# Key weights loaded later and in halves, x tiles loaded earlier, and small shifts in the start of the FFN

## What was changed

The key weights, before eight transfers of 128x1024 issued by GpSimd after the norms of tiles 4 to 11, become eight pieces of columns 0 to 511 (two each after the DMA transpositions of tiles 11 to 14 have landed) and eight of columns 512 to 1023 (after that of tile 15); the keys wait for the second half at j = 4. Tile 7 of x waits for value piece 5 in place of 7, tile 13 for nothing, tile 14 is behind the issue of transposition 10, and transpositions 11 to 15 follow the x loads. VectorE copies transposed tile 5 ahead of the statistics of tile 7, and attends tile 15 after one more drain. In the first FFN block the products 3 and the rails swap, T4 is made in one go, and the loads of the second unit's weights are issued after the last norm.

```diff
--- before.py
+++ after.py
@@ -106,7 +106,7 @@
     d_x = [sem("d_x%d" % q) for q in range(NT)]
     d_wva = [sem("d_wva%d" % c) for c in range(NCH)]
     d_wvb = [sem("d_wvb%d" % c) for c in range(NCH)]
-    d_wk = sem("d_wk")
+    d_wka, d_wkb = sem("d_wka"), sem("d_wkb")
     d_ab = sem("d_ab")
     d_wlo = [sem("d_wlo0"), sem("d_wlo1")]
     d_whi = [sem("d_whi0"), sem("d_whi1")]
@@ -189,11 +189,11 @@
             if q == 6:
                 e.wait_ge(d_wvb[3], 16)
             if q == 7:
-                e.wait_ge(d_wvb[7], 16)
-            if q >= 13:
-                s_norm_transpose(e, q - 3)
+                e.wait_ge(d_wvb[5], 16)
+            if q == 14:
+                s_norm_transpose(e, 10)
             e.dma_start(out=x_t[:, q, :], in_=x_h[q * 128:(q + 1) * 128, :]).then_inc(d_x[q], 16)
-        for q in range(13, NT):
+        for q in range(11, NT):
             s_norm_transpose(e, q)
         for q in range(NT + 5):
             if q < NT:
@@ -253,9 +253,14 @@
             e.wait_ge(a_xl, q + 1)
             e.tensor_scalar(out=x_t[:, q, :], in0=x_t[:, q, :], scalar1=t1s[:, q:q + 1],
                             scalar2=nmr[:, q:q + 1], op0=ALU.mult, op1=ALU.add).then_inc(g_t1, 1)
-            if 4 <= q < 12:
-                e.dma_start(out=wk_bf[:, q - 4, :],
-                            in_=wkT_h[(q - 4) * 128:(q - 3) * 128, :]).then_inc(d_wk, 16)
+            if q >= 11:
+                e.wait_ge(d_l1[q], 16)
+                if q < 15:
+                    g_load_wka(e, 2 * q - 22)
+                    g_load_wka(e, 2 * q - 21)
+        for c in range(NCH):
+            e.dma_start(out=wk_bf[:, c, 512:1024],
+                        in_=wkT_h[c * 128:(c + 1) * 128, 512:1024]).then_inc(d_wkb, 16)
         e.wait_ge(p_vmm, NV)
         e.dma_start(out=abA[:].rearrange("p c h k -> p (c h k)"), in_=abp_h[0:128, :]).then_inc(d_ab, 16)
         e.dma_start(out=abB[:].rearrange("p c h k -> p (c h k)"), in_=abp_h[128:256, :]).then_inc(d_ab, 16)
@@ -267,17 +272,14 @@
                 e.wait_ge(p_smm, NS[NT])
                 g_load_whi(e, 0)
                 g_T1(e, 0)
+            g_norm2(e, q)
             if q == 15:
-                e.wait_ge(p_pv, NT)
                 g_load_wlo(e, 1)
                 g_load_whi(e, 1)
-            g_norm2(e, q)
             if q == 13:
                 g_T3(e, 0)
                 e.wait_ge(v_T, 1)
-                g_diff(e, T4[0], B21(0), T2[0], 0, 2)
-            if q == 14:
-                g_diff(e, T4[0], B21(0), T2[0], 2, 4).then_inc(g_T, 1)
+                g_T4(e, 0)
         for Bk in range(NB - 4):
             u, b = Bk // 4 + 1, Bk % 4
             if b == 0 and u > 1:
@@ -305,6 +307,10 @@
         e.tensor_tensor(out=x_t[:, 15, 512:1024], in0=x_t[:, 15, 512:1024], in1=U[:, 7, :],
                         op=ALU.add).then_inc(g_fin, 1)
 
+    def g_load_wka(e, c):
+        e.dma_start(out=wk_bf[:, c, 0:512],
+                    in_=wkT_h[c * 128:(c + 1) * 128, 0:512]).then_inc(d_wka, 16)
+
     def g_norm2(e, q):
         e.wait_ge(v_aggr2, q + 1)
         e.tensor_tensor(out=tmpln[:, q:q + 1], in0=mv[:, q, 1:2], in1=ceps[:], op=ALU.add).then_inc(g_n2, 1)
@@ -333,8 +339,8 @@
             e.dma_start(out=whi[u % 2][:, i, :],
                         in_=wc_h[zc * 128:(zc + 1) * 128, :]).then_inc(d_whi[u % 2], 16)
 
-    def g_diff(e, out, a, b, z0=0, z1=4):
-        for z in range(z0, z1):
+    def g_diff(e, out, a, b):
+        for z in range(4):
             i = e.tensor_tensor(out=out[:, z, :], in0=a[:, z, :], in1=b[:, z, :], op=ALU.subtract)
         return i
 
@@ -355,7 +361,8 @@
 
     def g_T4(e, u):
         i = u % 2
-        e.wait_ge(g_T, gT(u, 3))
+        if u > 0:
+            e.wait_ge(g_T, gT(u, 3))
         g_diff(e, T4[i], B21(i), T2[i]).then_inc(g_T, 1)
 
 
@@ -418,8 +425,10 @@
             for c in range(NCH):
                 for eh in range(2):
                     t_values(e, q, c, eh)
-        e.wait_ge(d_wk, 16 * NCH)
+        e.wait_ge(d_wka, 16 * NCH)
         for j in range(NCH):
+            if j == 4:
+                e.wait_ge(d_wkb, 16 * NCH)
             if j == 1:
                 e.wait_ge(v_ve, NV)
             if j >= 2:
@@ -453,9 +462,9 @@
                     t_rails(e, 3, 4)
                 t_p7(e, Bk, j)
                 t_p6(e, Bk, j)
+                t_p3(e, Bk, j)
                 if Bk == 0 and j == 0:
                     t_rails(e, 2, 4)
-                t_p3(e, Bk, j)
                 if 1 <= Bk < NB - 1 and j == 0:
                     t_rails(e, 2 * Bk + 3, 4)
                 t_p2(e, Bk, j)
@@ -662,10 +671,11 @@
         v_norm1(e, 6)
         for q in range(4):
             v_half_out(e, q, 1)
-        v_norm1(e, 7)
         for q in range(5, NT):
             if q < NP:
                 v_norm_out(e, q)
+            if q == 5:
+                v_norm1(e, 7)
             if q >= 6:
                 v_values_out(e, q - 2)
             if q + 3 < NT:
@@ -692,9 +702,9 @@
                 v_drain(e, pi, 1, 0, x_t[:, tt, 0:512])
                 if 1 <= Bk < NB - 1 and j == 1:
                     v_S1(e, Bk + 1)
+                v_drain(e, pi, 2, 1, x_t[:, tt + 8, 512:1024])
                 if pi == 0:
                     v_attend(e, NT - 1)
-                v_drain(e, pi, 2, 1, x_t[:, tt + 8, 512:1024])
                 if 1 <= Bk < NB - 1 and j == 1:
                     v_S2(e, Bk + 1)
                 if Bk == 0 and j == 1:
```

## The computation

```python
# x: (8, 2048, 1024) f32; W: (2048, 1024); rails and w_cproj of an FFN with 4 heads, hidden size 16384
def layernorm(x): return (x - mean(x)) / sqrt(var(x) + 1e-5)
xl = layernorm(x)
kv = xl @ W.T;  K, V = kv[..., :1024], kv[..., 1024:]
attn = softmax(causal(xl @ K.T))            # the normed input itself is the query
x = x + (xl + attn @ V)
xl = layernorm(x)
z = block_diagonal(rail_maker, rail_up_proj) applied to xl      # 4 heads, 64 rails of 16
x = x + gelu(z) @ w_cproj.T                 # 16384 -> 1024, most of the arithmetic
```

## Where the time went without the edit

| what | value |
|---|---|
| median of 3 runs | 1098.97 us |
| the profiled execution | 1098.79 us |
| its span (core 0, the slowest) | 1097.1 us |
| spans of the other cores | 1090.3 to 1095.8 us |
| TensorE matmuls busy | 1073.0 us, 98% |
| VectorE, ScalarE, GpSimd busy | 72%, 41%, 42% |
| TensorE's waits over 0 to 300 us | ScalarE xlroll 10.0 us, VectorE xl_fm 5.4 us, GpSimd T 1.0 us |
| granted clock on core 0, 20 to 40 / 40 to 60 / 60 to 80 us | 0.97 / 0.86 / 1.00 |

### Profiler output for the unedited kernel

The page is one execution under the profiler, slowest core; times in us unless marked ns, Lnnn a source line. Parts: engine busy times, 40 slices in busy tenths (PEclk is TensorE's granted clock), DMA queues, the critical chain, the costliest instruction groups (busy, mean ns, idle before and its releaser), DMA issues.

```text
span 1097.1 us, 17525 instructions; the slowest of 8 cores (1090.3 to 1097.1 us)
## 1 busy us (share of the span) xinstructions
PE 1073.0 (98%) x5312; PEld 465.6 (42%) x5312; DVE 794.4 (72%) x1254; ACT 455.3 (41%) x540; POOL 463.5 (42%) x520
## 2 busy tenths in 40 slices
PE   5899999999999999999999999999999999999997
PEld 2444444443444444444444444444444444444443
DVE  4650256548877877888777778787778778887786
ACT  4533321113444444444444444444444444444442
POOL 5420022339445362616262625343443526162655
PEclk9899999999999999999999999999999999999999
DMA  9864024466340404040404132231404040404024
GB/s 188 200 131 77 9 45 74 79 110 97 61 77 1 78 1 77 1 78 1 77 3 76 19 59 38 41 57 22 77 2 78 1 77 1 78 1 78 1 116 192
DMA packets 68167, 67.98 MB, mean 62 GB/s; under 512 B 44144, under 2 KB 46192, under 8 KB 67824
## 3 DMA queue, kind: packets, MB, share of 16 engines
q0 software_dynamic: 22176, 39.86, 22.6%
q1 hardware_dynamic: 45904, 27.01, 9.9%
HBM read 88.08 MB, written 8.39 MB: 88 GB/s over the span
## 4 chain that ended last, share of the span: by engine, by line
PE 92%; POOL 3%; DMA 3%; issue 1%; DVE 1%; ACT 0%; DVEq 0%; POOLq 0%; ACTq 0%; SPq 0%
PE PS L570 71%; PE PS L496 5%; PE PS L511 5%; PE PS L562 4%; PE PS L483 4%; PE PS L538 3%; DMA wv_bf<-wvT 2%; POOL T L338 1%; DMA x_t<-x 1%; POOL wlo L338 0%; POOL wv_bf L242 0%; POOL wv_bf L245 0%; PE PS L526 0%; POOL whi L333 0%; POOL rstd L312 0%
## 5 line engine op out<-in xcount | busy, mean ns | idle before, releaser
L740 DVE TENSOR_TENSOR x_t<-PS,x_t 128x512 f32<-128x512 f32 x640 | 439.1, 687 | 164.0 <-PE PS L570 162.1
L925 ACT ACTIVATE h<-PS 128x2048 bf16<-128x2048 f32 x128 | 240.3, 1877 | 196.2 <-PE PS L562 196.2
L570 PE MATMUL PS<-T,h 128*128 128x512 bf16 x1024 | 263.4, 380 | 1.1 <-POOL T L338 1.0
L338 POOL TENSOR_TENSOR T<-wlo 128x512 bf16<-128x512 bf16 x64 | 72.0, 1152 | 296.8 <-DVE S L774 296.8
L338 POOL TENSOR_TENSOR T<-whi,T 128x512 bf16<-128x512 bf16 x124 | 143.9, 1192 | 57.5 <-DVE S L774 55.4
L901 ACT COPY x_t<-PS 128x512 f32<-128x512 f32 x128 | 74.6, 583 | 187.0 <-PE PS L570 187.0
L570 PEld LDWEIGHTS PS<-T,h 128*128 128x128 bf16 x1024 | 94.8, 98 | 122.1 <-issue 17.3
L570 PE MATMUL PS<-whi,h 128*128 128x512 bf16 x512 | 132.0, 380 | 0.0
L570 PE MATMUL PS<-whi,S 128*128 128x512 bf16 x512 | 131.3, 379 | 0.2
L570 PE MATMUL PS<-wlo,S 128*128 128x512 bf16 x512 | 131.4, 379 | 0.0
L570 PE MATMUL PS<-wlo,h 128*128 128x512 bf16 x512 | 131.4, 379 | 0.0
(11 more groups left out here) (86 smaller groups left out, 921.3 us busy)
## 6 DMA issues: line engine op xcount, KB each, us to landing
wlo<-wcT POOLq DMA_DIRECT2D x64, 256.0 KB, 7.1
whi<-wcT POOLq DMA_DIRECT2D x64, 256.0 KB, 10.2
x_t<-x SPq DMA_DIRECT2D x16, 512.0 KB, 8.3
y<-x_t SPq DMA_DIRECT2D x15, 512.0 KB, 3.5
wv_bf<-wvT POOLq DMA_DIRECT2D x16, 128.0 KB, 13.2
wk_bf<-wkT POOLq DMA_DIRECT2D x8, 256.0 KB, 6.9
abA<-abp POOLq DMA_DIRECT2D x1, 1024.0 KB, 9.8
abB<-abp POOLq DMA_DIRECT2D x1, 1024.0 KB, 14.0
```

Of the source, the lines that this page charges most:

```text
L338: i = e.tensor_tensor(out=out[:, z, :], in0=a[:, z, :], in1=b[:, z, :], op=ALU.subtract)
L570: i = e.matmul(bank(bk), A[:, z, j * 128:(j + 1) * 128], B[:, z, :], start=(first and z == 0), stop=(z == 3), skip_group_check=True)
L740: e.tensor_tensor(out=acc, in0=bank(bk), in1=acc, op=ALU.add).then_inc(v_cpe, 1)
L925: e.activation(out=h[Bk % 2][:, R % 2, :, :, :].rearrange("p z s t -> p z (s t)"), in_=bank(bk, 4).rearrange("p (z k) -> p z k", k=512), f ...
```

## On the chip

New time over old: 0.9934, so faster.

The changed kernel takes 1091.24 us (median), the kernel before 1098.9 us in the same comparison; the ratio is 0.9934 with a 95% interval of 0.9916 to 0.9951. That is 7.7 us less. The ratios count only executions in which no die ran at a lower granted clock (one of the kernel before did, and took 1268.05 us); the medians count all. In the profiled execution all cores ended within 1.8 us of each other (1087.7 to 1089.5 us), where before they had spread over 6.8 us (1090.3 to 1097.1 us).

A forecast was written before the change was run, and what follows sets the result against it. TensorE, busy 98% of the span, bounds the kernel, so only its idle microseconds count, almost all before 84 us. Core 0 gains 4.4 - 1 + 2.6 + 1 = 7 us, counted as 5.5: 1093.5 us, range 1090 to 1099.

The forecast's parts named there:

- the wait of 4.36 us: TensorE at 40.54 us, ahead of tile 5's values: most of the wait for VectorE's copy was expected to go, 4.4 us.
- The cap by the other cores: End of the kernel: the other cores ended 1.3 to 6.8 us before core 0, so 5.5 us count instead of 7.
- The sum for core 0: Core 0, first stages and FFN's start: 4.4 - 1 + 2.6 + 1 = about 7 us gained.
- Tile 7's norm: TensorE one tile after tile 5: tile 7 itself may hold it up for about a microsecond.
- The clock term: Core 0, 16 matmuls behind the wait: 6.18 us against 3.62 us at granted clock 0.86, so 2.6 us more gained.
- The FFN's start: First FFN block: 1.02 us of waiting for the fourth weight difference should go, as all four subtractions run together.
- Late keys: Start of the keys: slack about 2 to 8 us; strongest adverse way, a 5 us wait plus 2.6 us of clock, about 1101 us.

## Looking back

### Why the prediction was right in its number, and wrong about what made it

The forecast was 1093.5 us (1090 to 1099) and 1091.24 us was measured. The direction and the range held; the gain was 7.7 us against 5.4 us forecast.

**The main cause.** In the first 60 us of the kernel before the eight transfers of key weights (256 KB each) went out between the norms, from 30 to 58 us, and competed with x tiles 7 to 15 and with the DMA transpositions that TensorE needs next. Which core lost how much changed from core to core: 4.4 us on VectorE's copy of tile 5 on core 0, 2.7 us on a DMA-transposed tile on core 4. Two parts of the change cure this together: the key weights go out behind those transpositions, and SyncE asks for the x tiles earlier, above all for tiles 13 to 15, before the key weights come. What each part does to the first stages shows in the time at which TensorE begins with the keys, on the eight cores of the profiled execution:

| kernel | ratio to the kernel before | keys begin, us |
|---|---|---|
| before | 1 | 75.6 to 82.4 |
| only VectorE's copy of tile 5 moved | 1.0001 (0.9992 to 1.001) | 74.2 to 83.0 |
| only the key weights moved | 0.9979 (0.9967 to 0.9991) | 75.7 to 81.1 |
| key weights moved, x tiles asked for earlier | 0.9959 (0.9946 to 0.9971) | 74.6 to 76.9 |
| all of the change but the key weights | 0.9997 (0.9989 to 1.0006) | 76.4 to 85.6 |
| all of the change, but x tiles 13 to 15 held as before | 0.9964 (0.9952 to 0.9977) | 75.9 to 81.2 |
| all of the change | 0.9934 (0.9916 to 0.9951) | 74.5 to 76.3 |

These are single executions, and those of the fifth and sixth row were the longest of their kernels (1100.62 and 1095.63 us, medians 1098.33 and 1094.16 us); the ratios are from all. The fourth row took 1093.07 us against 1097.31 us, which is 4.2 us. The key weights alone gave about half of that, and the earlier x tiles without them nothing. With the key weights moved and tiles 13 to 15 still held, the last x tile met the moved key pieces: TensorE then waited 3.5 us for transposed tile 15 on the slowest core.

The Trainium skill, DMA: Bandwidth & Descriptors, section "Issuing engines are not separate DMA queues", states that transfers started by different engines end up on the same 16 DMA engines and interleave. The traces agree: the key weights are issued by GpSimd and the x tiles and transpositions by SyncE, and putting the key weights back raised the median landing of x tiles issued from 48 to 64 us from 4.7 to 6.5 us on the cores of the changed kernel to 8.2 to 16.6 us.

**The step that failed: the wait of 4.36 us was put down first to the order of VectorE's instructions.** That wait, TensorE's for VectorE's copy of tile 5, was the largest of the slowest core, and the new order, copy ahead of the statistics of tile 7, was to remove it. With only that order changed the wait did go, and the time stayed (ratio 1.0001, 0.9992 to 1.001): on the slowest core tile 7 of x was late, so TensorE stood 2.2 us for its norm, and then 2.8 us and 1.7 us for two transposed tiles. With only the key weights moved and the old order kept, no core waited more than 1.1 us at once for a copy, where in the kernel before core 0 waited 4.4 us and core 6 3.5 us. The prediction did name the key weights' traffic, but as a helper of this wait and not as the cause of the waits on all cores. To that extent the number was luck: it was added up from one core's waits, and the change also carried the cure for those of the others.

**The cap by the other cores was wrong.** It was held that the others ended 1.3 to 6.8 us before core 0 and would become the slowest, which took 1.5 us off the sum. But six of them had waited 0.6 to 3.0 us for a DMA-transposed tile, which core 0 had not, and these waits went too. The cores end within 1.8 us now. A glance at the waits of the second slowest core would have shown it.

**The sum for core 0 came near.** About 7 us were forecast for it, and its span fell by 7.6 us, from 1097.1 to 1089.5 us: 6.1 us ahead of the keys and 1.5 us behind them. Tile 7's norm was to hold TensorE for a microsecond; it took 0.25 us. A term that was not in the sum goes the other way: the waits for value weights on this core rose from 0.3 to 1.2 us.

**The clock term held.** Sixteen matmuls behind the long wait had taken 6.18 us against 3.62 us. From 40 to 45 us the granted clock there was 0.50, which is the lower of the two levels, 1.2 GHz, and from 46 us on 1.00; over 40 to 60 us that is 0.86. In the changed kernel it is 1.00, TensorE having stood for only 0.25 us, and the matmuls take 3.62 us. With the key weights put back, a wait of 7.08 us was followed by a clock of 0.83 from 60 to 80 us. The Trainium skill, TensorE: Matmul & The Clock Gate, section "Why this matters for your kernels", advises against longer idle gaps of TensorE between bursts of matmuls, since the clock then falls back to half; the rows of these two waits agree. Shorter waits came out either way. One of 2.04 us, on core 1 with only the key weights moved, was followed by 0.91 from 60 to 80 us; one of 2.74 us, on core 2 of the kernel before, left the clock at 1.00. So a late transfer can be paid for twice.

**The FFN's start was sized a little low.** 1.0 us was forecast. The changes there gave 1.5 us on core 0 (844.6 to 843.1 us from the first product to the end) and 1.3 us on the typical core when made alone: besides the 1.02 us for the fourth difference, 0.37 us ahead of a set of rails went.

**Late keys did not come.** About 2 to 8 us of slack were estimated, and a stop of 5 us was the way to 1101 us. No core waited for key weights. On core 0 the last two pieces of the first half were issued by 67.3 us and took 4.2 us in the median, so they were there by about 71.5 us, and the keys began at 76.34 us, some 5 us later. On core 5 it was closest: issued by 69.8 us, 4.9 us to landing, keys at 75.64 us, about a microsecond later. The estimate had set the keys at 82.43 us and the transpositions at 65 to 73 us as in the kernel before; both came forward, the transposition of tile 14 on core 0 to 61.15 us. The slack was thus below the low end of the estimate on the closest core.

**What stays open.** Between the two parts and the whole change lie 1.8 us by the medians (1093.07 and 1091.24 us, from two comparisons) and 0.25% by the ratios. The FFN's 1.3 to 1.5 us is most of it by the medians and half by the ratios. What the moved copy adds, now that x tiles come in time, is about half a microsecond by the start of the keys (76.9 and 76.3 us on the last core), and no run separates it. The earlier request of tile 7 was in every run that had the two parts together and was not tried by itself. That the key weights come in halves was not tried apart from their being late.

### What to carry to other kernels

A transfer that nobody waits for can still be the cause of the longest waits: look at what else the DMA engines carry while the late tile is on its way, before reordering the engine that waits for it. When bulk loads are moved out of a busy stretch, check what is issued in the stretch they move to; here the move gave 0.21% by itself and 0.41% when SyncE also asked for the x tiles earlier, and all of the rest without the move gave nothing that could be measured. And on several cores, read the waits of two or three of them, since the slowest core of one run shows only one of the forms that a late load takes.

### What the runs showed that was not expected

- DMA engines that are full and move little. With key weights, x tiles and transpositions at once, core 7 of the kernel with the key weights put back had twelve slices of 0.4 us in a row (56 to 60.8 us) at 90% busy or more with 39 to 130 GB/s. Core 0 of the changed kernel had eight in a row (52.4 to 55.6 us), equally busy, with 184 to 413 GB/s, and four (61.2 to 62.8 us, key pieces and a transposition on their way) with 100 to 136 GB/s. So the busy share alone didn't show that the transfers had slowed.
- A transposition's issue itself can stall: on that core 7 one took 9.5 us on SyncE's queue. The longest issue on each core was 4.4 to 9.8 us with the key weights put back, 1.3 to 5.9 us in the kernel before and 1.3 to 1.8 us in the changed kernel. The transpositions behind it are issued later.
- The spread shrank with the cause. The timed runs of the two parts together lie within 0.7 us (1092.82 to 1093.5 us) and those of the changed kernel within 0.7 us (1091.17 to 1091.82 us), while the kernel with the key weights put back ranged over 3.5 us (1097.16 to 1100.62 us).
- Moving the key weights can have a small price. When they alone were moved, TensorE waited 0.6 us on core 3 and 0.5 us on core 4 for the rail weights abB, whose transfer now follows them. In the changed kernel no core waited for them.
